# Attention scores from three bf16 parts in place of two fp32r parts

## What was changed

Queries and keys are held as three bf16 parts (high, middle, low) instead of two fp32r parts. Of the nine products of parts six are kept, as 48 rows per head. The negated maximum is split in two bf16 parts too and takes two rows, 48 and 49. The tiles stay 64 rows high, in the same places. The split gains a subtraction (`split_rest`, GpSimd) and a rounding (`split_mid`, ScalarE) for each of queries and keys, and VectorE gains two small operations per group (`split_maxima`). Stacking takes six DMAs in place of four, of half as many bytes a packet. The diff, cut to its core:

```diff
-    q_dram = nc.dram_tensor("q_parts", (3, D, 2 * NP, T), F32).ap()
-    k_dram = nc.dram_tensor("k_parts", (2, D, 2 * NP, T), F32).ap()
+    q_dram = nc.dram_tensor("q_parts", (3, D, 2 * NP, T), BF16).ap()
+    k_dram = nc.dram_tensor("k_parts", (3, D, 2 * NP, T), BF16).ap()
...
-        part_hi = sb("part_hi", [P, 2, T], F32R)
-        qs = [sb(f"qs{i}", [P, NP, T], F32R) for i in range(2)]
-        ks = [sb(f"ks{i}", [P, NP, T], F32R) for i in range(2)]
+        part = sb("part", [P, 2, 3, T], BF16)
+        qs = [sb(f"qs{i}", [P, NP, T], BF16) for i in range(2)]
+        ks = [sb(f"ks{i}", [P, NP, T], BF16) for i in range(2)]
...
-        maxrow = sb("maxrow", [16, 2, P], F32R)
+        negmax_part = sb("negmax_part", [P, 2, 2, 2, 2, NT], BF16)
+        maxrow = sb("maxrow", [32, 2, P], BF16)
...
+        PLACE = ((0, 1, 2), (1, 0, 2))
+        BLOCKS = (((0, 0, 3), (3, 0, 2), (5, 0, 1)), ((0, 0, 2), (2, 1, 2), (4, 0, 2)))
+        ROW = 48
...
-        ACT_AT = {"q_swap": (0, 5), "k_swap": (1, 7), "y_back": (1, 1), "q_hi": (1, 4), "k_hi": (2, 4),
+        ACT_AT = {"q_swap": (0, 5), "k_swap": (1, 7), "y_back": (1, 1), "q_hi": (1, 2), "q_mid": (1, 6), "k_hi": (2, 4), "k_mid": (2, 9),
...
-        POOL_AT = {"deviation2": (0, 5), "q_sin": (0, 7), "q_sum": (0, 8), "bias1": (1, 2), "q_lo": (1, 6),
+        POOL_AT = {"deviation2": (0, 5), "q_sin": (0, 7), "q_sum": (0, 8), "bias1": (1, 2), "q_rest": (1, 4), "q_lo": (1, 9),
...
-                   "k_lo": (2, 6), "add_even": (2, 7), "add_odd": (2, 9), "sub_even": (2, 9),
+                   "k_rest": (2, 6), "k_lo": (3, 2), "add_even": (2, 7), "add_odd": (2, 9), "sub_even": (2, 9),
...
             for s in range(2):
-                for r in range(2):
-                    rows = slice(64 * s + 16 * r, 64 * s + 16 * r + 16)
-                    part = r if which == 0 else 0
-                    src = dram[part:part + 2, :, NP * s + lo:NP * s + hi, :].rearrange("r d p t -> (r d) p t")
+                for at, first, n in BLOCKS[which]:
+                    rows = slice(64 * s + 8 * at, 64 * s + 8 * (at + n))
+                    src = dram[first:first + n, :, NP * s + lo:NP * s + hi, :].rearrange("r d p t -> (r d) p t")
                     to = qs[par][rows, lo:hi, :] if which == 0 else ks[par][rows, lo:hi, :]
...
+        def split_rest(eng, f, which):
+            eng.wait_ge(hi_done, 2 * f + 1 + which)
+            eng.tensor_tensor(rot_b[:, which, :], rot_a[:, which, :], part[:, which, 0, :],
+                              ALU.subtract).then_inc(rest_done, 1)
+
         def split_lo(eng, f, which):
-            eng.wait_ge(hi_done, 2 * f + 1 + which)
-            eng.tensor_tensor(rot_b[:, which, :], rot_a[:, which, :], part_hi[:, which, :].bitcast(F32),
+            eng.wait_ge(mid_done, 2 * f + 1 + which)
+            eng.tensor_tensor(part[:, which, 2, :], rot_b[:, which, :], part[:, which, 1, :],
                               ALU.subtract).then_inc(lo_done, 1)
...
-                pe.wait_ge(max_done, SLOTS * (NG * b + g + 1))
+                pe.wait_ge(max_split, NG * b + g + 1)
                 use.take(pe)
-                nc.tensor.transpose(use.ps[0:16, 0:P], negmax[:, g % 2, :, :, :].rearrange("p s q i -> p (s q i)"),
-                                    ident).then_inc(use.full, 1)
+                nc.tensor.matmul(use.ps[0:32, 0:P],
+                                 negmax_part[:, g % 2, :, :, :, :].rearrange("p s a q i -> p (s a q i)"),
+                                 ident_bf[:, :], start=True, stop=True).then_inc(use.full, 1)
...
+            def split_mid(f, which):
+                act.wait_ge(rest_done, 2 * f + 1 + which)
+                nc.scalar.activation(part[:, which, 1, :], rot_b[:, which, :], ACT.Copy).then_inc(mid_done, 1)
...
+            def split_maxima(b, g):
+
+                n = NG * b + g + 1
+                dve.wait_ge(max_done, SLOTS * n)
+                hi, whole = negmax_part[:, g % 2, :, 0, :, :], negmax[:, g % 2, :, :, :]
+                V.tensor_copy(hi, whole).then_inc(max_hi_done, 1)
+                dve.wait_ge(max_hi_done, n)
+                V.tensor_tensor(negmax_part[:, g % 2, :, 1, :, :], whole, hi, ALU.subtract).then_inc(max_split, 1)
```

## The computation

```python
q, k, v = x @ wq.T + bq, x @ wk.T + bk, x @ wv.T + bv       # heads of 8 channels
q, k = rope(q), rope(k)
att = softmax(where(causal, q @ k.T / sqrt(8), -1e10))      # 8 x 16 x 512 x 512
x = layernorm(x + (att @ v) @ wp.T + bp)
xq, xs = mx_quantize(x)    # blocks of 32, scale = max|x| / 7.5, nearest fp6 e2m3 value
wq6, ws = mx_quantize(weight)
out = layernorm(x + (xq * xs) @ (wq6 * ws).T + bias)
```

## Where the time went without the edit

| | |
|---|---|
| time, median of 3 runs | 431.56 us (426.71 to 432.9) |
| profiled execution, its own time | 429.37 us |
| its span | 427.6 us |
| busy: TensorE / VectorE | 364.7 us (85%) / 324.3 us (76%) |
| busy: ScalarE / GpSimd | 261.5 us (61%) / 245.7 us (57%) |
| row maxima on VectorE | 448 operations, 218.1 us |
| score products / softmax products | 148.1 us / 163.0 us, 512 each |
| a 128x16 operation on VectorE (block scales) | 175 ns |
| weight load of a 64x128 tile, fp32r / bf16 | 185 ns / 97 ns (150 to 350 us) |
| 128x512 subtraction of the low part, GpSimd / rounding to the high part, ScalarE | 1359 ns / 617 ns |
| DMA, all queues | 36.02 MB in 19883 packets |

### One profiled run, no edit

One profiled execution on the slowest core, in us unless ns is written; L12 is line 12 of the kernel. 1 busy time (PEld: TensorE's weight loads), 2 busy tenths in 40 slices (PEclk: granted clock), 3 DMA queues, 4 the chain that ended last, 5 costly groups with the idle time before them and its releaser, 6 DMA issues.

```text
span 427.6 us, 8668 instructions
## 1 busy us (share of the span) xinstructions
PE 364.7 (85%) x3137; PEld 211.6 (49%) x3137; DVE 324.3 (76%) x781; ACT 261.5 (61%) x510; POOL 245.7 (57%) x308
## 2 busy tenths in 40 slices
PE   3447999989899989999999999998998999988502
PEld 1225655555555645555555555655565555643301
DVE  3856677876898889878978898879987998741472
ACT  3410577665866876587767776678656776775121
POOL 7082165344694669565875679456943494357451
PEclk9855599999999999999999999999999999977855
DMA  5498941394128821892169513952188000000000
GB/s 181 151 141 204 123 54 74 101 148 66 66 76 111 118 98 52 123 130 99 51 99 127 127 43 73 132 93 66 52 115 123 16 3 27 28 26 0 2 25 25
DMA packets 19883, 36.02 MB, mean 84 GB/s; under 512 B 3056, under 2 KB 12048, under 8 KB 18816
## 3 DMA queue, kind: packets, MB, share of 16 engines
q1 hardware_dynamic: 18720, 33.30, 41.5%
q10 hardware_dynamic: 1120, 2.16, 2.7%
HBM read 22.35 MB, written 12.58 MB: 82 GB/s over the span
## 4 chain that ended last, share of the span: by engine, by line
PE 50%; DVE 18%; DMA 12%; ACT 10%; issue 5%; POOL 3%; SPq 1%; ACTq 0%; POOLq 0%; DVEq 0%
PE val_ps L559 13%; PE exp_ps L539 11%; PE max_ps L514 10%; DVE negmax L806 6%; DMA qs<-maxrow 5%; PE misc L483 5%; PE misc L469 4%; DMA ks<-k_parts 4%; ACT prob L698 4%; PE max_ps L519 3%; ACT rot_b L677 3%; POOL rnd L1064 2%; ACT x L710 2%; DVE rnd L888 1%; PE misc L476 1%
## 5 line engine op out<-in xcount | busy, mean ns | idle before, releaser
L806 DVE TENSOR_REDUCE negmax<-max_ps 128x1 f32<-128x384 f32 (+2 forms) x448 | 218.1, 529 | 51.1 <-PE max_ps L521 48.9
L698 ACT ACTIVATE prob<-exp_ps 128x512 f32<-128x512 f32 x320 | 185.7, 595 | 97.6 <-PE exp_ps L539 96.1
L539 PE MATMUL exp_ps<-qs,ks 64*128 64x128 f32 (+3 forms) x512 | 163.0, 390 | 16.2 <-ACT prob L698 11.0
L1034 POOL TENSOR_SCALAR_AFFINE_SELECT prob<-prob 128x512 f32<-128x512 f32 (+1 forms) x160 | 90.2, 567 | 133.6 <-ACT prob L698 133.2
L514 PE MATMUL max_ps<-ks,qs 64*128 64x384 f32 (+3 forms) x512 | 148.1, 372 | 14.5 <-DMA ks<-k_parts 10.2
L514 PEld LDWEIGHTS max_ps<-ks,qs 64*128 64x128 f32 x512 | 82.2, 194 | 74.3 <-issue 39.2
L539 PEld LDWEIGHTS exp_ps<-qs,ks 64*128 64x128 f32 x512 | 81.0, 190 | 54.3 <-ACT prob L698 29.2
L559 PE MATMUL val_ps<-prob,val 128*32 128x512 f32 (+3 forms) x1024 | 90.5, 450 | 0.0
L519 PE MATMUL max_ps<-causal_bf,pick_bf 64*128 64x256 bf16 (+1 forms) x320 | 84.8, 269 | 0.0
L521 PE MATMUL max_ps<-causal_bf,pick_bf 64*128 64x128 bf16 (+1 forms) x320 | 67.4, 212 | 0.0
L710 ACT ACTIVATE x<-x,nmr,rstd 128x128 f32<-128x128 f32 x60 | 28.9, 489 | 21.4 <-DVE nmr L853 21.4
(11 more groups left out here) (79 smaller groups left out, 342.8 us busy)
## 6 DMA issues: line engine op xcount, KB each, us to landing
qs<-q_parts SPq DMA_DIRECT2D x28, 256.0 KB
ks<-k_parts SPq DMA_DIRECT2D x28, 256.0 KB, 9.1
q_parts<-part_hi SPq DMA_DIRECT2D x16, 256.0 KB, 2.5
xT<-xT SPq DMA_DIRECT2D x8, 256.0 KB, 3.0
q_parts<-rot_b SPq DMA_DIRECT2D x8, 256.0 KB, 2.4
x_res<-x SPq DMA_DIRECT2D x8, 256.0 KB, 6.4
y<-x SPq DMA_DIRECT2D x8, 256.0 KB, 2.7
k_parts<-part_hi SPq DMA_DIRECT2D x7, 256.0 KB, 2.0
```

Of the source, the lines that this page charges most:

```text
L539: last = nc.tensor.matmul(exp_ps[k % 2][:, at:at + T - j * P], ks[par][half(s), p, j * P:(j + 1) * P], qs[par][half(s), p, j * P:T], start ...
L698: nc.scalar.activation(prob[g % 2][:, k, :], exp_ps[k % 2][:, :], ACT.Exp, scale=EXP_SCALE).then_inc(exp_done, 1)
L806: return V.tensor_reduce(to, scores, X, ALU.max, negate=True)
L1034: G.affine_select(out=at, in_=at, compare_op=ALU.is_ge, fill=0.0, base=0, pattern=pattern, channel_multiplier=-1).then_inc(masked, 1)
```

## A guess before measuring

From 60 to 360 us TensorE and VectorE were taken to bind in turns, VectorE next with a 270 us floor. 431.6 - 13 (stage) - 5 (start) + 2 (longer split chain) = 415.6, given as 415 us, range 400 to 428.

## On the chip

The edit cost 2.4% of the run time.

| | before | after |
|---|---|---|
| time, median | 430.85 us (4 runs, 426.71 to 432.9) | 440.25 us (4 runs, 438.5 to 443.51) |
| ratio | | 1.024, 95% interval 1.0141 to 1.0338 |
| profiled execution, its span | 427.6 us | 438.1 us |
| busy TensorE / VectorE | 364.7 / 324.3 us | 349.7 / 346.8 us |
| exponential banks (of 320) done from 60 to 360 us | 272 | 257 |

What follows compares the result with a forecast made beforehand.

Steps and rivals of the forecast that it cites:

- off the path at their 0.7 shares: Per sequence, two more 1.3 us GpSimd subtractions and two 0.6 us ScalarE operations were to add no time.
- a way to the other side: Around the rounding, late GpSimd work adds 2 us per sequence, VectorE's splits 10 us: 442 us; slower by over 2%, 0.09.
- 10 us for the splits: On VectorE, 24 splits of the maxima in the 300 us, some 0.4 us each: 10 us.
- 415.6 us: Whole kernel: 431.6 us less 13 and 5 us, plus 2 us for the longer split chain before the first scores.
- Faster products: On TensorE, a slot's 512 columns fall from about 0.43 to 0.22 us, up to 58 us for 280 slots.
- 13 us less in the 300 us of the stage: From 60 to 360 us, VectorE at 0.94 of the stage gives 287 us, 13 us less.
- 5 us less in the start: From 30 to 60 us, at half clock with TensorE nearly full, the change should give 5 us.
- VectorE as the next limit: From 60 to 360 us, VectorE's 260 us plus 10 us of splits set a floor of 270 us.
- a share read in 50 us: VectorE, busy 43.44 of 50 us from 160 to 210 us, was given 0.87 of the 300 us: 260 us.
- 0.94: VectorE's share of the stage, with waits for exponentials and the DMA of max rows remaining: 287 us.

Runs made afterwards that it cites:

- early place, maxima in one row: Changed kernel without GpSimd's first subtraction, keys' low part in group 2, slot 6, negated maxima in one bf16 row without splits: 407.88 us, ratio 0.9474.

## Looking back

### Why the prediction was wrong

**The outcome and its main cause.** The change made the kernel slower, 440.25 against 430.85 us (ratio 1.024), where 415 us was forecast. The main cause is the place at which GpSimd makes the low part of the keys: group 3, slot 2, behind four rounding operations and ahead of the dequantization. With GpSimd's first subtraction left out and that low part made in group 2, slot 6, the changed kernel took 419.67 us; with the same operations and only the place put back to group 3, slot 2, it took 439.46 us. This place costs 20 us, or 18 us by the ratios to the kernel before on each chip. The kernel with the early place leaves a part of the split out; that the whole split would run as fast with an early place is not shown.

**How the place costs it.** The late subtraction comes once in each of six sequences and stands ahead of two things. One is the dequantization on GpSimd: TensorE's waits for the dequantized rows are 7.3 us, five of them 1.4 us each, and 1.8 us with the subtraction in its early place. The other is the transfer of the rows of negated maxima for the next sequence. The program lets three transfers of the key parts wait for that subtraction, and the SP queue issues the maxima behind them: in one sequence the maxima were ready at 216.89 us, the subtraction was done at 220.05, the maxima were issued at 222.72 and landed at 225.15 us. With the early place such maxima were ready at 210.50 and issued at 210.53 us. TensorE waited 6.4 us in all for rows of maxima in the changed kernel, 5.1 us before, 1.8 us with the early place. In the kernel before, the low part was done some 8 us before the dequantization began (209.1 and 216.98 us in one sequence), and its transfers were issued in between.

The two waits shrink by 10 to 11 us together. The rest of the 20 us is not assigned by any run; half clock is the candidate, 45 us of it from 60 to 390 us with the late place and 27 us with the early one. The time from ScalarE's copy of the first rows of maxima of one sequence to that of the next, in us:

| kernel | 1 | 2 | 3 | 4 | 5 | 6 | 7 |
|---|---|---|---|---|---|---|---|
| before | 44.0 | 44.3 | 44.9 | 45.1 | 45.4 | 45.6 | 42.9 |
| one subtraction, early place | 38.9 | 43.7 | 45.7 | 45.2 | 45.7 | 45.8 | 39.9 |
| one subtraction, late place | 39.5 | 45.6 | 47.6 | 47.7 | 50.2 | 47.8 | 44.4 |
| early place, maxima in one row | 38.4 | 40.8 | 44.1 | 43.2 | 43.2 | 43.4 | 39.1 |

**The step that failed: "off the path at their 0.7 shares".** With this step the forecast put the added work of GpSimd and ScalarE at nothing. GpSimd's share of the whole stage, 0.63, says nothing of the 9 us in which it runs five long operations of the rounding and the dequantization with masks between them, and the subtraction that was moved into them had two in-order queues behind it. What mattered was the place and not the amount: one subtraction fewer at the late place gave 439.46 us, no better than the changed kernel. The forecast named a way to the other side that holds half of this: that the masks and the late low part hold up the value products and the transfer of the maxima, 442 us. The masks did not hold up value products, which waited 0.9 us for them from 60 to 360 us against 0.8 us before; the product of the dequantized rows waited instead. It put that at 2 us a sequence, where 18 to 20 us in six sequences are over 3 us each. Its 442 us is near the measured time partly by luck: 2 us in each of eight sequences and 10 us for the splits on top of 415.6 us give it, and those 10 us are in the 415.6 already.

**Faster products: the mechanism right, the gain in the steady stage too high.** The forecast was that a 512-column product falls from 0.43 to about 0.22 us of streaming; it was 0.23 us. From this, 13 us less in the 300 us of the stage and 5 us less in the start were forecast, with VectorE's new work counted. With the place put right and the splits still there, 276 exponential banks were done from 60 to 360 us against 272 before, which is some 4 us, an estimate. Most of the gain lies outside: the first interval of the table is 5.1 us shorter and the last 3.0 us, the five between are not shorter at all. With the splits taken out too the kernel took 407.88 us (ratio 0.9474, 22 us less than before), with TensorE's clock at 0.99 in the stage. So 419.67 us lies near the forecast 415 partly by luck.

**VectorE as the next limit: right, its terms wrong.** Its work in the stage was put at 260 us, by a share read in 50 us, and the new splits at 10 us, 0.4 us for the two 128x16 operations of a group. Over the 300 us VectorE was busy 251.3 us before, and a pair took 1.03 us, 26 of them 26.7 us. With the place put right it was busy 275.9 of the 300 us, a share of 0.92 where 0.94 was forecast. The splits cost 11 us when added alone to the kernel before (441.06 us), and 13 to 17 us when taken out of the changed kernel (425.95 us, ratio 0.9947), while VectorE's busy time changed by 24 and 26 us. So about half or somewhat more of the new work reached the end. In the kernel before with the splits, VectorE's waits for scores fell from 34.2 to 25.1 us, so some of the rest went into gaps that it had anyway.

**The clock: not foreseen.** From 60 to 360 us it was 1.00 before and 0.92 after. Half clock followed the wait for the dequantized rows in each of the five sequences: eight value products took 1.93 us there instead of 1.06. But it is not only a consequence of the late place. Six of the eleven stretches begin elsewhere, four at the same points of the program are left with the early place, and the kernel before with nothing but the splits added has two of 10 us from 60 to 360 us, each in a sequence that took 3 us more than the one behind it. When the score and softmax products were made twice, the clock was full and the time 447.32 us, so full clock bought with longer products does not pay. How many of the 20 us are the waits and how many the half clock was not separated.

**The account.** 430 us, plus 11 for the splits, minus 21 for the faster products with the transfers at half their bytes and one subtraction (441.06 to 419.67 us), plus 20 for the late place: 440 us. Each step is the difference of two measured kernels. That they add up to the changed kernel's time says little by itself; more is said by the kernel with both costs removed, 32 us shorter (440.25 to 407.88 us), where one by one they gave 13 to 17 and 20 us. The gain was real and the place took nearly all of it back.

### What to carry to other kernels

When a chain gets another step and its end is put in a later slot, follow what stands behind that end on each in-order queue: the next operation of its engine, and the next transfer of the queue that waits for it. A transfer that isn't urgent must not wait ahead of one that is. Shares of busy time over a stage don't show this; the timeline of the ten microseconds around the new place does. And where a faster engine begins to wait, look at its granted clock before counting its gain.

### What the hardware showed that was not expected

A VectorE operation on 16 columns took from 174 ns to 1.16 us. The timeline of the changed kernel, VectorE and GpSimd in order of time:

```profile
251.01 0.64 POOL L1079 TENSOR_SCALAR_AFFINE_SELECT prob<-prob 128x512 f32<-128x512 f32 x1 [1.08 <-ACT prob L718]
251.19 0.49 DVE L852 CAST negmax_part<-negmax 128x16 bf16<-128x16 f32 x1
251.62 1.16 POOL L463 TENSOR_TENSOR part<-rot_b,part 128x512 bf16<-128x512 f32 x1
251.71 1.10 DVE L854 TENSOR_TENSOR negmax_part<-negmax,negmax_part 128x16 bf16<-128x16 f32 x1
```

The copy ends at 251.68 us, 0.03 us after the mask that was running when it began (251.65); the subtraction ends at 252.81, 0.03 us after GpSimd's own subtraction (252.78). Where no GpSimd operation runs beside them, at 375.80 us for one, copy and subtraction take 0.17 and 0.18 us. The median of the 32 copies is 176 ns, that of the subtractions 547 ns. The Trainium skill, "SBUF — State Buffer", section "SBUF: two separate sides", says that the two engines share a port pair as an exclusive lock, so that the one that comes second is blocked until the other's instruction is over; for VectorE this holds for operations in a two-port mode and for those with two inputs in SBUF, the latter only against a GpSimd operation that reads SBUF. The trace agrees: the 26 subtractions that took over 0.4 us all end within 0.04 us after a GpSimd operation, and the six that took 0.17 or 0.18 us have none under way when they begin. Not every GpSimd operation does this: beside one on 128x4 values that ran from 345.73 to 346.78 us, a copy took 0.17 us. So such a small VectorE operation has to be priced by the GpSimd operation beside it, not by its size. No run here moved the GpSimd operations away to measure it.
